# Negative part and prelu of a projection step moved into the step after it, and a wait for stores moved to the first v of an image

**Profiler page.** One profiled execution on the slowest core, in us unless ns is written; L12 is line 12 of the kernel. 1 busy time (PEld: TensorE's weight loads), 2 busy tenths in 40 slices (PEclk: granted clock), 3 DMA queues, 4 the chain that ended last, 5 costly groups with the idle time before them and its releaser, 6 DMA issues.

```text
span 4242.1 us, 168578 instructions
## 1 busy us (share of the span) xinstructions
PE 3736.8 (88%) x70112; PEld 2831.7 (67%) x70112; DVE 2317.2 (55%) x4084; ACT 1726.9 (41%) x3365; POOL 785.1 (19%) x669
## 2 busy tenths in 40 slices
PE   7998999899899998999988999889988999887877
PEld 3686478468647886578855788458874688755554
DVE  4254335425433775347752577426764277677777
ACT  3253335325333553235532454324543255444444
POOL 0062025005301331023300233003320033200000
PEclk9999999999999999999999999999999999988799
DMA  7114323511433777347773478616786177699999
GB/s 264 38 56 152 126 55 105 192 53 51 156 126 117 243 242 236 128 151 245 253 245 94 159 244 272 232 53 197 244 277 204 29 233 245 219 352 349 354 343 347
DMA packets 571360, 814.45 MB, mean 192 GB/s; under 512 B 67872, under 2 KB 406784, under 8 KB 570624
## 3 DMA queue, kind: packets, MB, share of 16 engines
q1 hardware_dynamic: 356864, 515.44, 37.9%
q10 hardware_dynamic: 213760, 288.39, 19.3%
HBM read 499.65 MB, written 288.36 MB: 186 GB/s over the span
## 4 chain that ended last, share of the span: by engine, by line
PE 45%; issue 16%; ACTq 10%; ACT 9%; DVE 9%; DMA 8%; DVEq 1%; POOL 0%; SPq 0%; POOLq 0%
PE lo L484 11%; ACTq L877 8%; PE hi L484 8%; PE hi L451 7%; ACT rbuf L901 6%; PE hi L455 5%; PE lo L514 4%; PE hi L618 3%; DVE nmax L720 3%; DMA attended<-obuf 3%; DMA out<-t_main 3%; PE hi L539 2%; ACT prob L888 2%; PE hi L543 2%; DVE t_main L802 2%
## 5 line engine op out<-in xcount | busy, mean ns | idle before, releaser
L888 ACT ACTIVATE prob<-lo,nmax 128x160 f32<-128x160 f32 x1600 | 490.4, 398 | 602.7 <-DVE nmax L720 602.7
L564 PE MATMUL hi<-zc,wout 97*128 97x256 f32 (+1 forms) x2400 | 502.1, 360 | 143.8 <-ACT zc L895 143.8
L564 PEld LDWEIGHTS hi<-zc,wout 97*128 97x128 f32 x2400 | 420.0, 195 | 233.5 <-ACT zc L895 188.4
L759 DVE SCALAR_TENSOR_TENSOR zbuf<-rbuf,unleak,zbuf 128x1280 f32<-128x1280 f32 x200 | 356.5, 1783 | 399.6 <-ACT rbuf L901 399.6
L484 PE MATMUL lo<-v_img,wconv 32*32 32x320 f32 (+8 forms) x16128 | 482.9, 500 | 63.7 <-issue 63.7
L514 PE MATMUL lo<-k_img,qdiag 128*128 128x160 f32 x3200 | 509.3, 307 | 29.5 <-POOL qdiag L392 24.9
L392 POOL TENSOR_TENSOR qdiag<-q_img,signed_quarter 128x640 f32<-128x640 f32 x320 | 519.0, 1623 | 8.5 <-PE lo L514 8.3
L402 POOL TENSOR_TENSOR t_apart<-t_rest,quarter 128x388 f32<-128x388 f32 x320 | 269.0, 841 | 1234.0 <-PE hi L543 1234.0
L514 PEld LDWEIGHTS lo<-k_img,qdiag 128*128 128x128 f32 x3200 | 456.1, 194 | 37.7 <-issue 31.5
L484 PEld LDWEIGHTS lo<-v_img,wconv 32*32 32x32 f32 x16128 | 322.1, 103 | 215.7 <-issue 152.9
L618 PE MATMUL hi<-k_img,wout 96*128 96x320 f32 x960 | 342.8, 508 | 91.2 <-ACT k_img L935 84.8
(11 more groups left out here) (75 smaller groups left out, 4069.7 us busy)
## 6 DMA issues: line engine op xcount, KB each, us to landing
xa<-x SPq DMA_DIRECT2D x192, 800.0 KB, 7.7
xbuf<-x SPq DMA_DIRECT2D x200, 640.0 KB, 5.5
out<-zbuf ACTq DMA_DIRECT2D x200, 640.0 KB, 4.4
attended<-obuf ACTq DMA_DIRECT2D x960, 80.0 KB
t_main<-x SPq DMA_DIRECT2D x120, 640.0 KB, 10.2
out<-t_main ACTq DMA_DIRECT2D x120, 640.0 KB, 7.7
t_main<-x SPq DMA_DIRECT2D x64, 800.0 KB, 11.2
zt<-attended SPq DMA_DIRECT2D x200, 240.0 KB, 5.5
```

Source lines behind the costliest of these rows:

```text
L564: mm = pe.matmul(pr_parts[n][:, f, :], wout[:, 128 * f:128 * f + 128], zc[:, m, y:z], start=True, stop=True)
L759: dve.scalar_tensor_tensor(out=z, in0=rbuf[:, :], scalar=unleak[:, 3:4], in1=z, op0=ALU.mult, op1=ALU.add).then_inc(z_done, 1)
L888: act.activation(prob[:, m, q].rearrange("p (n c) -> p n c", n=NQ), s_ps[n][:, H * a:H * a + H].rearrange("p (c n) -> p n c", n=NQ), ACT.E ...
```

**Timings so far.**

| | before |
|---|---|
| time, median of 3 runs | 4235.29 us (4230.52 to 4239.51) |
| the profiled execution: its own time | 4244.04 us |
| its span | 4242.1 us |
| TensorE busy | 3736.8 us, 88% |
| VectorE busy | 2317.2 us, 55% |
| ScalarE busy | 1726.9 us, 41% |
| GpSimd busy | 785.1 us, 19% |
| DMA, mean over the span | 192 GB/s |
| window 1500 to 1560 us (projection steps): TensorE busy, granted clock, DMA | 55.28 of 60 us, 1.00, 243 GB/s |
| window 1620 to 1669 us (the last steps of that image) | 33.28 of 49 us, 0.79, 204 GB/s |

**Computes.**

```python
q = prelu(bn(conv1x1(feature, q_w), ...), q_alpha)      # 32 channels, k and val likewise
att = softmax(matmul(qr, kr), axis=-1)                  # along H, for each column (B*W of them)
for w, g, b, m, var, d in (d1 (d=1), d2 (d=3), d3 (d=5)):
    t = relu(bn(dconv(val, w, d), g, b, m, var))        # 3x3, dilated
    branches.append(matmul(att, t))
res = concatenate(branches, axis=0).reshape(B, W, H, 3 * IC).transpose(0, 3, 2, 1)
out = prelu(bn(conv1x1(res, o_w), ...) + feature, o_alpha)
```

**Patch.** ScalarE's `columns` takes the negative part of projection step u-1 in step u, right after the copies of `zc`, and issues the store of the output after the exponentials. VectorE's `columns` does the prelu of step u-1 after the row maxima of step u+1 and before the residual of step u. The last step's negative part and prelu follow the loop. The waits of ScalarE and VectorE for the stores of attended rows, which stood at the head of the rows stage, are gone; VectorE alone waits for them, ahead of the first write of `v_img`.

```diff
                     else:
+                        if s == 0:
+                            for i in (0, 1):
+                                dve.wait_ge(att_out[i], b * (NH * ATT_DMAS * 16) + 16)
                         dve.scalar_tensor_tensor(
                             out=v_img[...]
...
             def rows_to_qkvt(b, k=None):            # VectorE
                 dve.wait_ge(pv_done, b * NCH + 2)
-                for m in (0, 1):
-                    dve.wait_ge(att_out[m], b * (NH * ATT_DMAS * 16) + 16)
...
                     if u + 1 < WG:
                         row_max(U + 1, 1 - m)
                     if k is not None:
+                        if u > 0:
+                            prelu_out(k * NCH + (u - 1), 1 - m)
                         for n in range(len(PR_PARTS)):
                             residual(k * NCH + u, k, u // 2, n, m)
                     turn_rest(U, m)
-                    if k is not None:
-                        prelu_out(k * NCH + u, m)
                     if u > 0:
                         normalise(b, U - 1, (u - 1) // 2, 1 - m)
                 keep_last_tile(b * NCH + (WG - 1), 1)
+                if k is not None:
+                    prelu_out(k * NCH + (WG - 1), 1)
                 normalise(b, b * NCH + (WG - 1), NH - 1, 1)
...
                 if k is not None:                   # ScalarE, rows_to_qkvt
                     act.wait_ge(pr_done, k * (3 * NCH) + 1)
-                for m in (0, 1):
-                    act.wait_ge(att_out[m], b * (NH * ATT_DMAS * 16) + 16)
...
                     if k is not None:               # ScalarE, columns
                         keep_zc(k * NCH + u, m)
                         if u > 0:
-                            store_out(k, u - 1, 1 - m)
+                            negative_part(k * NCH + (u - 1), 1 - m)
                     if u + 1 < WG:
                         exponentials(U + 1, 1 - m)
+                    if k is not None and u > 0:
+                        store_out(k, u - 1, 1 - m)
                     if u > 1:
                         store_attended(b, u - 2, m)
-                    if k is not None:
-                        negative_part(k * NCH + u, m)
                 keep_first_tiles(b * NCH + (WG - 1), 1)
+                if k is not None:
+                    negative_part(k * NCH + (WG - 1), 1)
```

**Forecast.** TensorE was taken to set the pace in the 200 projection steps. From 4235 us, 100 us of waits for `zc` and 12 us between images came off, about 4123 us; predicted 4125 us, range 4095 to 4180 us.

**After the run.**

| | before | after |
|---|---|---|
| time, median | 4237.4 us (4230.52 to 4240.9, 4 runs) | 4189.65 us (4182.01 to 4196.43, 4 runs) |
| the profiled execution: its own time | 4244.04 us | 4193.11 us |
| its span | 4242.1 us | 4191.1 us |
| TensorE / VectorE / ScalarE busy | 3736.8 / 2317.2 / 1726.9 us | 3741.6 / 2267.4 / 1704.9 us |
| an ordinary projection step | 7.46 us | 7.22 us |

The account below looks back on a forecast made before the run.

Parts of the forecast that it names:

- TensorE sets the pace, and stands still once a step for `zc`: Projection steps: TensorE's wait for ScalarE's copy of `zc`, 143.8 us in all, should vanish in ordinary steps, gaining some 100 us.
- The new loop is an estimated 6.5 us, TensorE's step 6.9 us: Projection steps: copies 1.2, negative part 1.2, prelu 1.55, four store issues 2.5 us fit barely within TensorE's step.
- The second buffer should cover the later store of the output: Projection steps: the output store leaves about 1 us later in its step, which the second buffer should cover.
- The moved waits for the attended stores free up to 2.7 us between images, some 12 us: Between images: stores of attended rows held ScalarE's first `leak`; the change frees up to 2.7 us each time, some 12 us.
- No gain in the last steps of an image: Last steps of an image: held by the issue of DMAs on ScalarE's queue, so no gain expected there.
- The strongest way to the other side: Projection steps: loop takes 8 us instead of 6.5, each step 0.5 us longer, kernel about 4335 us; slower given 0.08.

**Why the prediction was wrong.**

The forecast was 4125 us in a range from 4095 to 4180 us, with a chance of 0.88 of faster; measured were 4189.65 us. The direction was right, the size less than half.

**The main cause of the measured outcome.** In the projection steps the pace is set neither before nor after by TensorE, but by a loop through ScalarE and VectorE that holds the issue of three attended stores on ScalarE's queue. The change turned one such loop into another of nearly the same length: it took the normalising, the row maxima and the exponentials out, and put the copies for the projection and the output's issue in. What it gained came from something that was not in the forecast: the prelu, moved to another place in the step, no longer meets GpSimd's multiply for `qdiag`, and its mean fell from 1783 to 1550 ns. What shows it: with the kernel before left as it was, but that multiply held back until the prelu is done, an ordinary projection step (mean of 30 steps of each image, from the second on) fell from 7.46 to 7.21 us and the time to 4198.99 us (ratio 0.991, 0.987 to 0.995); the change has 7.22 us and 0.9889 (0.9866 to 0.9912). The columns stages of the five images with projections lost 42 us by that one wait and 40 us by the change: 0.24 us in each of the 33 steps ahead of the last seven of an image. The medians differ by 48 us, with 40 us inside the interval; the remaining 8 us were not traced to the change. That the direction came out as forecast was luck: the mechanism that was to give the gain gave none that the runs show.

**What kept the forecast gain away** is the issue of the stores. With nothing altered in the changed kernel but the queue that issues the attended stores (SyncE's instead of ScalarE's), its step fell to 6.73 us and its time to 4139.78 us; the kernel before, with that move alone, fell to 6.86 us a step and 4167.97 us. Most ordinary steps then take TensorE's own 6.6 to 6.7 us in both orders (127 and 121 of 150).

**"TensorE sets the pace, and stands still once a step for `zc`": half right.** The wait was there, 143.8 us, and it fell to 93.8 us. But it was read as a gap that one instruction ahead of the copies had made. It was the slack of a longer loop: it fell nearly as far, to 98.5 us, when the order stayed and only GpSimd's multiply was held back. Moving the negative part out of the copies' way only let them wait for something else, the end of the store issues (in one step of the timeline after, issued until 1511.65, the copies begun at 1511.70).

**"The new loop is an estimated 6.5 us, TensorE's step 6.9 us": the step that failed.** The loop itself had been named (copies, negative part, prelu, four issues), and its terms were mis-sized. With the landing wait taken out by a third buffer it measured 7.15 us: from the copies to the start of the negative part 1.13 us, the negative part up to the prelu 1.30 us, the prelu 1.55 us, then 3.18 us from its end to the next copy, where 2.5 us were summed for four issues. Of those, 0.57 us passed from the output's issue to the first attended one, 0.18 us from the prelu to the output's, and the three attended issues took 2.39 us. Before, those three took 2.01 us (both are means over the ordinary steps); issued straight behind the output's 640 KB they are slower: 245 of the 960 lasted over 0.6 us, 70 before. With the attended stores issued ahead of the output's, the three took 2.04 us again. And TensorE's own step is 6.63 us, not 6.9 us (the shortest steps of each kernel whose attended issues were out of the way), so that 6.9 us was no floor. The loop stayed longer than TensorE's step, by 0.5 us, instead of becoming shorter. Nor was the loop's length before taken into account: 7.18 us on average where GpSimd was not in the way, against which 7.15 us with the third buffer, or 7.22 us without it, is no gain.

**"The second buffer should cover the later store of the output": right for the output, and blind to the other buffer.** The output's later store held nobody. The attended stores, which now leave after the output's, did: VectorE's wait for them ahead of normalising rose from 66.9 to 400.3 us. That is the largest new wait of VectorE, and the chain of waits from 1500 to 1530 us gives it 28.5%. Yet a third buffer, which left 3.3 us of it, took only 0.07 us off a step and 13 us off the median, with intervals that overlap. VectorE had time to spare there. With the order of the two stores turned round, VectorE waits for the other one (219.9 us for the output's landing), and the kernel took 4193.39 us.

**"The moved waits for the attended stores free up to 2.7 us between images, some 12 us": wrong.** With those waits moved alone the ratio was 1.0014 (0.9984 to 1.0045). The reading was that ScalarE, idle for 12 us and free of its stores at 1663.31, was held by their landing until 1669.08. It is not: without the wait it starts its first instruction of the next image 3.7 to 5.3 us after its last issue, against 4.3 to 5.5 us with it. Only where the engine goes on to another loop does the wait show (3.15 us before, 0.49 us after), once in the kernel. The microseconds lie ahead of the wait, on the way round the loop over images: in the kernel before, ScalarE's branch at the end of that loop is over at 1664.03 and the next instruction of its queue starts 4.66 us later, with the wait for the stores behind it. What fills them was not tried.

**"No gain in the last steps of an image": right.** The last seven took 63.9 us before and 64.8 us after in the first projection image, and in the others the two differ by 1.8 us at most.

**The strongest way to the other side** (the loop comes out at 8 us because the output's store waits for the later prelu, and the copies queue behind it) had the right mechanism and too high a price: it came out at 7.15 us, 7.22 us with the landing wait. That is about the loop's length before without GpSimd in the way, so the new order lost nothing and gained nothing of its own.

**What to carry to other kernels.**

Before moving the instruction ahead of a late one, follow the chain of waits through a whole step: if the busiest engine stands nowhere in it, a loop of the others sets the pace, and only what leaves that loop, net of what enters it, counts. Issuing a DMA is work of the engine that issues it (here 0.39 to 0.56 us each on ScalarE's queue, as medians), and an instruction whose duration changes from step to step (here 1.55 and 2.10 us) may have met another engine: both can be cheaper to mend than the order of the work (here one edit of the queue gave 73 us and one wait on GpSimd 36 us, where the change gave 48 us). A large wait is not always a large cost: 400 us of waiting went with a third buffer, for 13 us.

**What the runs showed of the hardware.**

**Issues behind a large store.** An attended store (128 rows of 640 bytes) takes ScalarE's queue 0.555 us to issue, as a median, but up to 3.4 us. Three of them took 2.01 us when issued some 2 us after the output's 640 KB, 2.42 us right behind it, and 2.04 us when put ahead of it.

**Moving an issue moves only the issue.** With the changed kernel's attended stores on SyncE's queue, the output's landing did not get faster, but slower: 6.5 us after its issue instead of 5.0 us, and the loads of `xbuf` 7.8 instead of 6.5 us. The Trainium skill, "DMA: Bandwidth & Descriptors", section "Issuing engines are not separate DMA queues", says that DMAs started by different engines run on the same 16 DMA engines, so that spreading them saves only the sequencer's time, which is usually small beside the DMA. The trace agrees with the first half. The second half does not carry over to this kernel: that time, 2.4 us in each step of 7.2 us, was part of the loop that set the pace.

**The prelu beside GpSimd.** In the kernel before, 33 of the 200 prelus met no `qdiag` multiply of GpSimd and took 1.56 us on average; the 86 that overlapped one by over 0.5 us took 2.05 us. In 162 cases the multiply had begun first, and it kept its 1.61 us. After the change none of the 200 prelus overlapped one, and they took 1.55 us. Where the prelu came first, GpSimd paid most. This is from the kernel before with its attended stores issued by SyncE:

```profile
1499.99 1.69 DVE L772 SCALAR_TENSOR_TENSOR zbuf<-rbuf,unleak,zbuf 128x1280 f32<-128x1280 f32 x1 [1.10 <-ACT rbuf L914]
...
1500.29 2.85 POOL L405 TENSOR_TENSOR qdiag<-q_img,signed_quarter 128x640 f32<-128x640 f32 x1
```

That multiply takes 1.60 us alone. The Trainium skill, "SBUF — State Buffer", section "Who interferes with whom", says that a VectorE instruction with two inputs in SBUF contends with a GpSimd instruction that reads SBUF, and that the one that came second waits for the other. These numbers agree with it for the one that came second: 2.85 us is the multiply's 1.60 us and nearly the rest of the prelu that was under way. But the prelu that came first was longer too: in the 180 such cases of that kernel it took 1.82 us on average, not 1.55 us.
